# Four-strip scores and a reordered slot in a four-layer attention kernel

## The diff under test

Scores are issued over all four strips in one go, after all exponentials of the slot before, and one reduction takes all maxima. Masks are added by strips: the causal and the window mask as blocks of 32 rows, the key mask from a copy on every partition. In light slots, the rows (`xt`) are transposed two slots ahead, keys and queries are projected directly behind the scores, values behind the transposed scores, and the maxima are transposed into the bank of the output projection (`ps_w`) instead of that of keys and queries. ScalarE and VectorE follow this order, and the router's ranks come one slot earlier. The mask tables are loaded later. The core of the diff (`project` is split into `keys`, `values` and `queries`, whose matmuls stay as they were):

```diff
     c[:, C_ID:C_TRI] = i == j
-    c[:, C_CAUSAL:C_WIN] = np.where(j <= i, 0.0, NEG)
-    c[:, C_WIN:C_ALL] = np.where((j >= i - WINDOW_HALF) & (j < i + WINDOW_HALF + 1), 0.0, NEG)
+
+    causal = np.where(j <= i, 0.0, NEG)
+    window = np.where((j >= i - WINDOW_HALF) & (j < i + WINDOW_HALF + 1), 0.0, NEG)
+    for at_, m in ((C_CAUSAL, causal.T), (C_CAUSAL + BANKS * P, causal), (C_WIN, window)):
+        blocks = m.reshape(BANKS, ROWS, P).transpose(1, 0, 2).reshape(ROWS, BANKS * P)
...
-        def masked(n, g, w, x_):
-            mm(ps_s[:, g, :].rearrange("p (h k) -> p h k", h=SLOTS), w, x_.unsqueeze(1).to_broadcast([P, SLOTS, P]),
-               start=True, stop=False)
+        def project(n):
+
+            wait(pe, mt_sb, n["t"])
+            if n["l"] != 0:
+                keys(n)
+            values(n, n["t"] + 1)
+            queries(n)
+
+        def project_qk(n):
+
+            t = n["t"]
+            wait(pe, qk_lo_ready, t)
+            wait(pe, mt_sb, t - 1)
+            wait(pe, xt_sb, t + 1)
+            if n["l"] != 0:
+                keys(n)
+            queries(n)
+
+        def masked(blocks, strips):
+
+            for k in range(BANKS):
+                for g in strips:
+                    at_strip = slice(ROWS * g, ROWS * (g + 1))
+                    mm(ps_s[:, g, :].rearrange("p (h b k) -> p h b k", h=SLOTS, b=BANKS)[:, :, k, :], blocks[at_strip, k, :],
+                       ident_b[at_strip, ROWS * g:ROWS * (g + 1)].unsqueeze(1).to_broadcast([ROWS, SLOTS, ROWS]),
+                       start=k == 0, stop=False, tile_position=(ROWS * g, 0))
+
+        def keys_masked(n, strips):
+            for g in strips:
+                at_strip = slice(ROWS * g, ROWS * (g + 1))
+                mm(ps_s[:, g, :].rearrange("p (h k) -> p h k", h=SLOTS), ecol_b[at_strip, 0:1].to_broadcast([ROWS, P]),
+                   kmask[n["s"]][at_strip, :].unsqueeze(1).to_broadcast([ROWS, SLOTS, P]), start=True, stop=False,
+                   tile_position=(ROWS * g, 0))
...
-            for half in range(2):
-                wait(pe, probs_ready, 4 * (t - 1) + 2 * half + 2)
-                strips = range(2 * half, 2 * half + 2)
+            if l == 2 and n.get("first_l"):
+                pe.wait_ge(causal_ready, 1)
+            wait(pe, probs_ready, 4 * t)
+            strips = range(BANKS)
+            if mask == "keys":
+                keys_masked(n, strips)
+            elif mask is not None:
+                masked(win_b if mask == "window" else causal_b[:, 0], strips)
+            for u in range(SLOTS):
+                c, e = u // PAIR, u % PAIR
                 for g in strips:
-                    if mask == "keys":
-                        masked(n, g, one_b[:].to_broadcast([P, P]), kmask[n["s"]])
-                    elif mask is not None:
-                        masked(n, g, ident_b[:], mask[:])
-                for u in range(SLOTS):
-                    c, e = u // PAIR, u % PAIR
-                    for g in strips:
-                        at_strip = slice(ROWS * g, ROWS * (g + 1))
-                        q_ = qbd[p][at_strip, c, e, :].bitcast(BF16).rearrange("p (k two) -> p two k", two=2)[:, 1, :]
-                        k_ = kT[p][at_strip, 0 if l == 4 else c, :].bitcast(BF16).rearrange("p (k two) -> p two k", two=2)[:, 1, :]
-                        last = mm(ps_s[:, g, P * u:P * (u + 1)], q_, k_, start=mask is None and u == 0,
-                                  stop=u == SLOTS - 1, tile_position=(ROWS * g, 0))
-                last.then_inc(scores_ready, 1)
+                    at_strip = slice(ROWS * g, ROWS * (g + 1))
+                    q_ = qbd[p][at_strip, c, e, :].bitcast(BF16).rearrange("p (k two) -> p two k", two=2)[:, 1, :]
+                    k_ = kT[p][at_strip, 0 if l == 4 else c, :].bitcast(BF16).rearrange("p (k two) -> p two k", two=2)[:, 1, :]
+                    last = mm(ps_s[:, g, P * u:P * (u + 1)], q_, k_, start=mask is None and u == 0,
+                              stop=u == SLOTS - 1, tile_position=(ROWS * g, 0))
+            last.then_inc(scores_ready, 1)
...
             if not plain:
-                for g in range(BANKS):
-                    masked(n, g, mask[:], ident_b[:])
+                masked(win_b if mask == "window" else causal_b[:, 1], range(BANKS))
...
+
+        def maxima_t_apart(n, w_free):
+            wait(pe, maxima_ready, n["t"] + 1)
+            w_free()
+            nc.tensor.transpose(mt_bank(False), mb[:], ident_b[:]).then_inc(mt_psum, 1)
...
+            now["first_l"] = first and now["s"] == 0
             if now["ok"]:
                 scores(now)
-            if rk_["ok"] and rk_["l"] == 3:
-                if first and rk_["s"] == 0:
-                    pe.wait_ge(ld_router, 16 * 2)
-                router(rk_, u_of(rk_), tail=not ff["ok"])
-            if ranked:
-                rank(ranked, ff["t"] if ff["ok"] else NT - 1)
             if ff_behind:
-
                 ff_output(rk_)
                 now["ffwait"] = rk_["j"] * NS + rk_["s"] + 1
                 maxima_t(now)
                 av(prev)
+                if ranked:
+                    wait(pe, ffln_step, 5 * (rk_["j"] * NS + rk_["s"]) + 1)
+                    rank(ranked, ff["t"])
                 if ff["l"] == 0:
                     fxt(ff, 2)
-                    scores_t(now)
-                xt(nxt)
-                if ff["l"] != 0:
-                    scores_t(now)
-                project(nxt, first and nxt["s"] == 0)
+                scores_t(now)
+                xt(nxt, nxt["t"])
+                if first and nxt["s"] == 0:
+                    attn_loaded(nxt["l"])
+                project(nxt)
                 wo(prev, False, w_free)
+                if nn["l"] != 1:
+                    xt(nn, nn["t"])
             else:
                 if nxt["ok"]:
-                    xt(nxt)
+                    if first and nxt["s"] == 0:
+                        attn_loaded(nxt["l"])
+                    project_qk(nxt)
+                if rk_["ok"] and rk_["l"] == 3:
+                    if first and rk_["s"] == 0:
+                        pe.wait_ge(ld_router, 16 * 2)
+                    router(rk_, u_of(rk_), tail=not ff["ok"])
+                if ranked:
+                    rank(ranked, ff["t"] if ff["ok"] else NT - 1)
                 if prev["ok"]:
                     av(prev)
                 if now["ok"]:
-                    maxima_t(now)
-                if nxt["ok"]:
-                    project(nxt, first and nxt["s"] == 0 and nxt["l"] > 0)
+                    maxima_t_apart(now, w_free)
+                if nn["ok"] and nn["l"] != 1:
+                    xt(nn, nn["t"] - 1)
+                if ff["ok"] and ff["l"] == 0:
+                    fxt(ff, 2)
                 if now["ok"]:
                     scores_t(now)
-                if ff["ok"] and ff["l"] == 0:
-                    fxt(ff, 3)
+                if nxt["ok"]:
+                    if nxt["l"] == 0 and nn["l"] == 0:
+                        wait(pe, ctxt_sb, nn["j"] * NS + nn["s"] + 1)
+                    if ff["ok"] and ff["l"] == 0:
+                        wait(pe, fxt_sb, u_of(ff) + 1)
+                    values(nxt, nn["t"] + 1 if nn["ok"] and nn["l"] != 1 else nxt["t"] + 1)
                 if prev["ok"]:
                     wo(prev, first and tau - 1 == 0, w_free)
...
             if ff_behind:
-                mt_evac(now)
+                mt_evac(now, True)
                 if ff_now:
                     fxt_evac(ff, u_of(ff))
                 xt_evac(nxt)
                 exps(now)
                 qk_evac(nxt)
+                if nn["l"] != 1:
+                    xt_evac(nn)
             else:
-                if nxt["ok"]:
-                    xt_evac(nxt)
-                if now["ok"]:
-                    mt_evac(now)
                 if nxt["ok"]:
                     qk_evac(nxt)
                 if now["ok"]:
-                    exps(now, range(4) if not ff_now else range(2))
-                if ff["ok"] and ff["l"] in (0, 3):
+                    mt_evac(now, False)
+                if nn["ok"] and nn["l"] != 1:
+                    xt_evac(nn)
+                if ff_now:
                     fxt_evac(ff, u_of(ff))
...
         def maxima(n):
             t = n["t"]
-            for half in range(2):
-                wait(dve, scores_ready, 2 * t + half + 1)
-                last = V.tensor_reduce(mb[:].rearrange("p (g r) -> p g r", g=BANKS)[:, 2 * half:2 * half + 2, 0:SLOTS],
-                                       ps_s[:, 2 * half:2 * half + 2, :].rearrange("p g (h k) -> p g h k", h=SLOTS),
-                                       AX_X, ALU.max, negate=True)
-            last.then_inc(maxima_ready, 1)
+            wait(dve, scores_ready, t + 1)
+            V.tensor_reduce(mb[:].rearrange("p (g r) -> p g r", g=BANKS)[:, :, 0:SLOTS],
```

(141 more changed lines are left out.)

23 lines of the change are left out of this document (9 added, 14 removed).

## The computation

```
x = _L0(ctx, ctx, x, mask, ...)   # LN(x + attn), then LN(x + FF(x)); keys masked
x = _L1(ctx, x, ...)              # LN(x + attn(x, ctx))
x = _L2(x, ctx, ...)              # LN(x + attn(x, x), causal); LN(x + attn(x, ctx)); LN(x + moe(x))
x = _L3(x, ctx, ctx, ...)         # window attention, gate, RMS norm
# attn: softmax(q @ k.T * scale + mask) @ v, then the output projection
```

## The kernel as it stood

| | |
|---|---|
| time, median of 3 | 2574.62 us (2570.72 to 2575.63) |
| profiled execution, time and span | 2572.03 us, 2570.2 us |
| TensorE matmul, busy | 2325.6 us, 90% |
| VectorE, busy | 1525.4 us, 59% |
| ScalarE, busy | 1079.6 us, 42% |
| GpSimd, busy | 944.7 us, 37% |
| granted TensorE clock, mean | 0.975 |

### Its profile

One profiled execution on the slowest core, in us unless ns is written; L12 is line 12 of the kernel. 1 busy time (PEld: TensorE's weight loads), 2 busy tenths in 40 slices (PEclk: granted clock), 3 DMA queues, 4 the chain that ended last, 5 costly groups with the idle time before them and its releaser, 6 DMA issues. The chain is left out here.

```text
span 2570.2 us, 78594 instructions
## 1 busy us (share of the span) xinstructions
PE 2325.6 (90%) x29652; PEld 1900.8 (74%) x29653; DVE 1525.4 (59%) x3344; ACT 1079.6 (42%) x2772; POOL 944.7 (37%) x1190
## 2 busy tenths in 40 slices
PE   6999899899899899899898994999999997999997
PEld 4867767767767767767766864999999994666665
DVE  4676676676677677677676676111111114888885
ACT  2344334334334334334334342555555552444443
POOL 3434354344344354354344353200000004556662
PEclk9999999999999999999999997999999997999998
DMA  9201001001001001000000002511111111111110
GB/s 214 95 2 35 2 18 31 6 18 31 5 19 31 6 19 31 6 18 31 6 18 19 2 19 88 173 37 37 35 36 37 37 33 52 50 55 51 51 55 19
DMA packets 89114, 98.12 MB, mean 38 GB/s; under 512 B 23808, under 2 KB 80288, under 8 KB 88736
## 3 DMA queue, kind: packets, MB, share of 16 engines
q1 hardware_dynamic: 79040, 67.20, 8.7%
q0 software_dynamic: 9440, 27.29, 3.4%
q10 hardware_dynamic: 384, 0.01, 0.0%
HBM read 62.21 MB, written 32.24 MB: 37 GB/s over the span
## 5 line engine op out<-in xcount | busy, mean ns | idle before, releaser
L1365 DVE TENSOR_REDUCE mb<-ps_scores 128x8 bf16<-128x1024 f32 x320 | 377.5, 1220 | 107.9 <-PE ps_scores L767 107.8
L1727 POOL TENSOR_TENSOR qbd_all<-qT,consts 128x512 fp32r<-128x512 f32 x160 | 166.4, 1040 | 662.4 <-ACT kT L1112 264.0
L1374 DVE RECIPROCAL rs<-ps_o 128x256 f32<-128x256 f32 x160 | 280.8, 1755 | 43.8 <-PE ps_o L822 41.5
L1126 ACT ACTIVATE pt_all<-ps_scores 128x512 f32<-128x512 f32 x512 | 264.1, 604 | 71.6 <-PE ps_scores L795 71.6
L974 PEld LDWEIGHTS ps_scores<-tiles,w_now 128*128 128x128 f32 x2272 | 266.3, 193 | 5.7 <-ACT w_now L1197 1.3
L974 PE MATMUL ps_scores<-tiles,w_now 128*128 128x128 f32 x2272 | 266.9, 276 | 1.5 <-ACT w_now L1197 0.9
L984 PE MATMUL ps_w<-arena,tiles 128*128 x1136 | 257.1, 379 | 2.5 <-ACT tiles L1205 2.5
L1205 ACT ACTIVATE tiles<-ps_scores,b1s 128x128 f32<-128x128 f32 x568 | 154.1, 382 | 233.6 <-PE ps_w L984 231.2
L1833 POOL DMA_INDIRECT arena<-sorted_y,pidx x64 | 65.9, 1029 | 493.8 <-ACT pidx L1231 478.6
L984 PEld LDWEIGHTS ps_w<-arena,tiles 128*128 128x128 f32 x1136 | 210.4, 190 | 28.5 <-issue 2.9
L1750 POOL TENSOR_TENSOR rstd<-ve,neghalf 128x1 f32<-128x1 f32 x192 | 106.2, 553 | 338.2 <-DVE ve L1385 329.8
(11 more groups left out here) (237 smaller groups left out, 4844.8 us busy)
## 6 DMA issues: line engine op xcount, KB each, us to landing
tiles<-sorted_x SPq DMA_DIRECT2D x72, 128.0 KB, 2.0
sorted_y<-tiles SPq DMA_DIRECT2D x71, 128.0 KB, 1.7
w_experts<-in_L_xattn_e_w SPq DMA_DIRECT2D x6, 1024.0 KB, 12.3
arena<-in_L_xattn_e_w POOLq DMA_DIRECT2D x12, 384.0 KB, 4.1
ct_scratch<-cT SPq DMA_DIRECT2D x32, 128.0 KB, 1.7
x_scratch<-x2b_all SPq DMA_DIRECT2D x32, 128.0 KB, 1.7
arena<-x_scratch SPq DMA_DIRECT2D x32, 128.0 KB, 2.0
cT<-ct_scratch SPq DMA_DIRECT2D x32, 128.0 KB, 2.1
```

Of the source, the lines that this page charges most:

```text
L1126: nc.scalar.activation(pt[:, 4 * g:4 * g + 4, :].rearrange("p h q -> p (h q)"), ps_s[:, g, :], ACT.Exp, bias=bias, scale=LAYER[l]["scale"] ...
L1365: last = V.tensor_reduce(mb[:].rearrange("p (g r) -> p g r", g=BANKS)[:, 2 * half:2 * half + 2, 0:SLOTS], ps_s[:, 2 * half:2 * half + 2, : ...
L1374: V.reciprocal(rs[:], ps_o[:, 2:4, :]).then_inc(recip_ready, 1)
L1727: G.tensor_tensor(qbd[p].bitcast(F32R), qT[:].unsqueeze(2).to_broadcast([P, KC, PAIR, P]), hmask.unsqueeze(1).unsqueeze(3).to_broadcast([P ...
```

## A guess before measuring

The prediction took TensorE's work to bound the kernel: 2574.6 us, less 183 of removed work, plus 20 of waiting in the last stage, less 10 of recovered idle time, is about 2402. It forecast 2400 us, range 2325 to 2480.

## Measured

Run time went down by 4.4%.

The changed kernel takes 2459.94 us (2456.71 to 2465.89), the one before 2572.67 us in the same comparison: a ratio of 0.9564, 95% interval 0.9542 to 0.9585, 113 us less. The profiled execution has a span of 2457.2 us.

The account below looks back on a forecast made before the run.

Parts of the forecast that it names:

- the size of the removed work: All slots: smaller score matmuls save 64 us, causal and window masks 45 per 32 slots, key mask 29; together about 183.
- First step that failed: Wherever the change acts, TensorE sets the pace, busy 1268.8 of 1396 us in the first stage; its savings mostly shorten the time.
- The value projection: Light slots: moved behind the transposed scores, with the output projection it covers nearly all of the 2.06 us of exponentials.
- The maximum: Single maximum starts later, but its 2.36 us have query and key projections and the weighted sum beside them.
- Second step that failed: Last stage: TensorE, busy 377.6 of 410 us against VectorE's 341, sets the pace; 58 us saved, 20 given back.
- The charge of 20 us for waiting on all exponentials: Last stage, value projection not moved: scores wait for all four exponentials, 0.6 us in each of 32 slots.
- 10 us of idle time coming back: First stage: of 127 us that TensorE idles, 10 to 40 us return, part lost to VectorE's fuller queue; 10 counted.
- The strongest way to the other side: Exponentials, scores, maximum, transpose become the limit: 1.4 us more in each of 160 slots, about 2615 us; slower given 0.05.

## Review

### Why the prediction was right on the total and wrong on its reason

**The total.** 2400 us was forecast (2325 to 2480), 2460 measured. The direction held, and the size of the removed work held: TensorE's busy time fell by 173 us where 183 had been worked out, and sixteen small matmuls over four strips took 0.40 us each time. What failed is the step from there to the time.

**First step that failed: "TensorE time that goes away should mostly come off the end".** It rested on TensorE's busy share of 91% in the first stage. That share was high because TensorE's instructions stood one behind another inside a ring: exponentials, scores, maximum, transposed maximum, projections, transposed scores, exponentials. With the smaller work alone, in the old order, the kernel took 2562.0 us, 12 to 14 us less than before and not the 125 us that the sum gave the first stage. With the new order alone and the old work it took 2516.5 us, 58 less. Both together give 113. Even at full clock a causal slot, with 1.8 us less for TensorE, became only 0.77 us shorter in the old order and 0.68 in the new one.

The main cause of the gain is the new order, in which keys and queries are projected before and beside the maximum and values beside the exponentials; it takes them out of the ring. It gives 58 us by itself, and with it the smaller work gives 56 more instead of 12 to 14. Put back into the ring with nothing else changed, the key and query projection made the kernel take 2596.5 us, 137 more than the changed one and 20 more than the one before. Of this, 56 us are clock that was not granted; at full clock a slot without a mask became 1.25 us longer. The new places of the values and of the row transposition were not tried by themselves.

**How the two need each other.** It is not that the smaller work counts only in the new order: at full clock the two add up. Take the distances between successive transposed maxima at full clock, at the ten of sixteen places of a pass where each of the four kernels has at least five of them. By their medians, over eight passes, the smaller work takes 23 us off the old order and 24 off the new one, and the new order takes 53 off by itself. Over all sixteen places, some of which rest on one to three distances, the smaller work takes off 41 and 42 us.

What couples the two is the granted clock. In the first stage its mean was 0.98 before, 0.96 with the smaller work in the old order, 0.98 with the order alone and 1.00 with both. Over all 127 distances, the clock that was not granted (length times one minus the mean granted share) comes to 24 us before, 58 with the smaller work in the old order, 31 with the order alone and 2 with both. It costs time: with the smaller work in the old order, the first causal slot of a pass took 11.7 us at a mean clock of 0.85 and 10.1 at 1.00, and seven executions of that kernel went from 2549.5 us at a mean clock of 0.970 to 2576.1 at 0.958. So the smaller work in the old order loses to the clock most of what it gains. In the old order with the smaller work TensorE has only the output projection beside the four exponentials (2.06 us) and waited for them 86 us in 79 slots, with both changes 26 us in 72. At the one place that was read closely, a wait of 0.87 us for exponentials and one of 0.36 us stood ahead of 3 us at a granted clock of 0.50; at the same place of the kernel before TensorE was busy for 7.2 of 8 us and the clock was 1.00.

**The value projection.** It was forecast to cover nearly all of the wait for the exponentials in light slots. It does: 0.21 us are left in a causal slot, and 0.66 on average in a slot with a key mask.

**The maximum.** The forecast set the later, single maximum beside the query and key projections and the weighted sum. It begins behind other work of VectorE, 1.2 us after the scores in one causal slot, and TensorE waited 43 us for maxima in the first stage, against 10 before; with the new order alone it was 44 us, so this belongs to the order. It also waited 42 us for VectorE's normalised rows, against 7 before and 21 with the order alone.

**Second step that failed: the last stage.** It was to save 58 us and give 20 back. It became 8 us longer. The prediction set VectorE's 341 of 410 us beside TensorE's 378 and called TensorE the limit. But VectorE's operations there depend on one another, with gaps of 0.15 to 0.26 us between them that are not counted as busy. In sixteen slots of 12.5 us before the change VectorE was idle for 1.5 us each: 0.6 in such gaps, 0.4 waiting for the weighted sum and 0.3 for scores. After the change it was idle for 1.1 us of 13.0. With half of the reciprocal left out of the changed kernel, 0.80 us less for VectorE in each slot and no less work for any other engine, the kernel took 2433.8 us, 26 less than the changed one, and the last stage fell by 31. That VectorE set this stage before the change as well is likely from these idle times, but no run takes work off VectorE in the kernel before. The charge of 20 us for waiting on all exponentials had the wrong cause: scores and maxima in halves again left the time at 2463.3 us.

**Why the last stage became longer.** VectorE's products of two inputs in SBUF are held up while GpSimd multiplies: beside a product of GpSimd of about 1.05 us, 0.43 us became 1.15 and 0.48 became 1.51 in one slot. The change moved GpSimd's expansions of the queries beside them, and it is the smaller work that did so: with the new order alone they kept their old lengths and the last stage took 426.3 us. With half of the expansion the two took 0.43 and 0.48 us again, the last stage 23 us less and the kernel 2435.0 us. The Trainium skill states this on the page "SBUF — State Buffer" (§ Who interferes with whom): a VectorE instruction with two SBUF inputs contends with a GpSimd instruction that reads SBUF, and the port pair that they share is an exclusive lock. The trace agrees: all 13 of the longer of the two products without one of GpSimd's beside them took 0.5 us, and the 19 with one took 1.1 to 2.0. The same section lets the order of issue decide which of the two is held up; by the rows of this trace VectorE's product begins first in 18 of those 19, by 0.16 us or more, and still ends 0.28 to 0.29 us behind GpSimd's, so the measured starts don't bear that out. Over the stage the two products take 31 us more than before and the sum behind the first of them 5 more; the last normalisation's product, which now meets GpSimd in 10 slots instead of 29, takes 11 less and the maxima 5 less. In all VectorE is busy for 21 us more and idle for 13 less, which makes the 8. TensorE's granted clock in the stage also fell, from 0.97 to 0.95; what that cost wasn't separated.

**The sum of the misses.** The last stage was forecast 38 us shorter and came out 8 us longer, 46 of the 60 us by which the total missed. The first stage was forecast 135 us shorter, with 10 us of idle time coming back, and came out 124 shorter. That it is right in size is luck: the forecast put all of it on the smaller work and nothing on the new order for its own sake, which alone gave 58.

**The strongest way to the other side** named the ring, priced it at 1.4 us in a slot and took it for unlikely. About 1.1 of the 1.8 us that a causal slot lost in TensorE work did not come off in either order, but with the smaller work in the old order the kernel took 2562.0 us and not the 2615 of that rival.

### What to carry to other kernels

A busy share of 90% doesn't show that an engine's amount of work is the limit: an engine that does its work inside a ring with others is busy most of the time, and taking work off it pays only as far as the ring gets shorter. Lay one slot out in order of time, write down the ring and what stands inside it without need, and move that beside the ring's waits on other engines. Test order and amount of work apart, and compare the granted clocks before adding up what each gave: the waits that smaller work leaves open can cost in clock what the work gave. For every stage, add the dependent gaps to the busy time of the second busiest engine: at 85% with such gaps VectorE was the limit of the last stage after the change.

### What the runs showed of the hardware

- Sixteen score matmuls of 32 rows over four strips take 0.40 us, eight over two strips take 0.40 us as well: at two strips side by side a small matmul costs twice as much as at four. The page "TensorEngine Tiling (Array Packing)" of the Trainium skill (§ Key Properties) says that different tiles run in parallel; the trace agrees, with 0.40 us for twice the matmuls.
- In the old order with the smaller work the granted clock was 0.50, the lower of the two levels of 1.2 and 2.4 GHz, from 390 to 393 us, behind two us in which TensorE was busy for 0.21 and 0.64 and so idle for 1.15 in all. Three us at 0.50 are 1.5 us of full clock. So a wait of about 1 us in a slot can cost more than itself. The first stage of the changed kernel, whose causal slot shows one wait of 1.35 us, kept a mean of 1.00.
- VectorE's maximum over 2048 elements in PSUM took 2.28 us with GpSimd's products beside it and without; its products of two SBUF inputs, 0.48 us alone, took 1.1 to 2.0 beside them.
